# A leaky-score graph attention layer: sums read out bank by bank, shift rows turned earlier, row maxima placed earlier

## The diff under test

The copy of the sums is cut into four instructions, one for each bank, each waiting for its own bank's last product, and each bank of the next chunk waits for its own copy alone. The shift rows of the next chunk are turned at five steps before its start, ahead of that step's products, with that step's scores put behind the products; their copy by ScalarE moves from two steps before the chunk to four before it. The 24 row maxima of the chunks 1 to 3 are placed at steps 0 to 7, then 8, 9, 11, 12, 14, 15, 17, 18, then 20 to 34 in twos; before they stood at 0 to 11, 16 to 30 in twos and 32 to 38 in twos.

```diff
--- before.py
+++ after.py
@@ -1001,9 +1001,11 @@
         s2_out, span_ok, near_ok = sem("l2_s2_spread"), sem("l2_span"), sem("l2_near")
         nearest_ok, pool_step, shift_ok = sem("l2_nearest"), sem("l2_pool_step"), sem("l2_shift_cols")
         rows_ok, shifts_kept = sem("l2_rows_turned"), sem("l2_shifts_kept")
-        MAX_AT = {**{j: j for j in range(12)}, **{16 + 2 * i: 12 + i for i in range(8)},
-                  **{32 + 2 * i: 20 + i for i in range(4)}}
+        MAX_AT = {**{i: i for i in range(8)}, **{8 + 3 * i // 2: 8 + i for i in range(8)},
+                  **{20 + 2 * i: 16 + i for i in range(8)}}
         TAKE_AT, ELU_AT = 2, (4, 7, 10, 13)
+        ROWS_AHEAD = 5
+        bank_done = sem("l2_bank_done")
 
         def l2_consts(pool):
             nc.gpsimd.memset(key_cols, 0.0).then_inc(l2c, 1)
@@ -1059,7 +1061,7 @@
             def rows(c):
                 pe.wait_ge(shift_ok, c + 1)
                 if c:
-                    pe.wait_ge(A.sim, c * T - 1)
+                    pe.wait_ge(A.sim, c * T - ROWS_AHEAD + 2)
                 else:
                     pe.wait_ge(near_ok, 1)
                 into = psum[:, 4, :].bitcast(BF16)
@@ -1073,6 +1075,8 @@
                     pe.wait_ge(shifts_kept, c + 1)
                 if n >= 2:
                     pe.wait_ge(A.sim, n - 1)
+                if (n + ROWS_AHEAD - 3) % T == 0 and n + ROWS_AHEAD - 3 < NT:
+                    pe.wait_ge(shifts_kept, (n + ROWS_AHEAD - 3) // T + 1)
                 over, fifth = psum[:, 4 + 2 * (n % 2), :], psum[:, 5 + 2 * (n % 2), :]
                 where = no_edge_T[:, j, CH * c:CH * c + CH]
                 pe.matmul(over, keys_over[0:ROWS, P * j:P * j + P], shifts[0:ROWS, CH * c:CH * c + CH], start=True,
@@ -1084,14 +1088,16 @@
             def sums(n):
                 c, j = n // T, n % T
                 pe.wait_ge(A.lo, n + 1)
-                if j == 0 and c:
-                    pe.wait_ge(A.taken, c)
                 e = probs_hl[n % 4]
                 for t in range(TC):
+                    if j == 0 and c:
+                        pe.wait_ge(A.taken, TC * (c - 1) + t + 1)
                     o = psum[:, t, 0:D + 1]
                     pe.matmul(o, e[:, 0, P * t:P * t + P], G[:, j, 0, 0:D + 1], start=(j == 0), stop=False)
                     pe.matmul(o, e[:, 0, P * t:P * t + P], G[:, j, 1, 0:D + 1], start=False, stop=False)
                     last = pe.matmul(o, e[:, 1, P * t:P * t + P], G[:, j, 0, 0:D + 1], start=False, stop=(j == T - 1))
+                    if j == T - 1 and t < TC - 1:
+                        last.then_inc(bank_done, 1)
                 last.then_inc(A.summed, 1)
 
             rows(0)
@@ -1100,11 +1106,14 @@
             scores(1)
             scores(2)
             for n in range(NT):
-                if n + 3 < NT:
-                    if (n + 3) % T == 0:
-                        rows((n + 3) // T)
+                turn_rows = (n + ROWS_AHEAD) % T == 0 and n + ROWS_AHEAD < NT
+                if turn_rows:
+                    rows((n + ROWS_AHEAD) // T)
+                elif n + 3 < NT:
                     scores(n + 3)
                 sums(n)
+                if turn_rows:
+                    scores(n + 3)
 
         def l2_scalar(act):
             A = A2
@@ -1120,10 +1129,14 @@
                 act.activation(shifts[0:ROWS, CH * c:CH * c + CH], bank[0:ROWS, 0:CH], ACT.Copy).then_inc(shifts_kept, 1)
 
             def take(c):
-                act.wait_ge(A.summed, c * T + T)
                 if c:
                     act.wait_ge(A.ep, c * TC * 2)
-                act.activation(sums2, psum[:, 0:TC, 0:D + 1], ACT.Copy).then_inc(A.taken, 1)
+                for t in range(TC):
+                    if t < TC - 1:
+                        act.wait_ge(bank_done, c * (TC - 1) + t + 1)
+                    else:
+                        act.wait_ge(A.summed, c * T + T)
+                    act.activation(sums2[:, t], psum[:, t, 0:D + 1], ACT.Copy).then_inc(A.taken, 1)
 
             def elu(i):
                 act.wait_ge(A.ep, 2 * i + 2)
@@ -1155,8 +1168,8 @@
                     act.wait_ge(A.summed, n - 3)
                 act.activation(probs_hl[n % 4][:, 0], logit[n % 3], ACT.Exp).then_inc(A.hi, 1)
                 if n + 2 < NT:
-                    if (n + 2) % T == 0:
-                        rows_kept((n + 2) // T)
+                    if (n + ROWS_AHEAD - 1) % T == 0 and n + ROWS_AHEAD - 1 < NT:
+                        rows_kept((n + ROWS_AHEAD - 1) // T)
                     over(n + 2)
                 if c and j in ELU_AT:
                     elu((c - 1) * TC + ELU_AT.index(j))
@@ -1226,7 +1239,7 @@
             def rates(i):
                 b = i % 2
                 if i % TC == 0:
-                    dve.wait_ge(A.taken, i // TC + 1)
+                    dve.wait_ge(A.taken, i + TC)
                 dve.reciprocal(tiny[:, 2 + b:3 + b], sums2[:, i % TC, D:D + 1]).then_inc(A.ep, 1)
                 dve.wait_ge(A.ep, 2 * i + 1)
                 if i >= 2:
```

## The computation

```python
h = features @ W
s1 = h @ attn[:256, 0]
s2 = h @ attn[256:, 0]
e = leaky_relu(s1[:, None] + s2[None, :], negative_slope=0.2)
e = where(adjacency > 0, e, -9e15)
attention = softmax(e, axis=1)
return elu(attention @ h)
```

## The kernel as it stood

| what | value |
|---|---|
| time, median of 3 runs | 1086.17 us (1085.42 to 1087.39) |
| the profiled execution: its time, its span | 1098.84 us, 1097.1 us |
| TensorE matmul, VectorE, ScalarE busy, share of the span | 81%, 77%, 64% |
| granted TensorE clock, 518 to 530 us | 0.96 |
| 530 to 542 us | 0.61 |
| 542 to 566 us | 1.00 |
| 566 to 578 us | 0.86 |
| 578 to 614 us | 1.00 |
| 614 to 626 us | 0.51 |
| 626 to 638 us | 0.63 |
| 638 to 662 us | 1.00 |

### Profiler output for the unedited kernel

How to read it: one execution, slowest core, us unless ns; L and a number is a source line. 1 busy time by engine, 2 the same in 40 slices (tenths; PEclk the granted TensorE clock), 3 DMA queues, 4 the chain that set the end, 5 groups by cost and what they waited for, 6 DMA issues and landing times.

```text
span 1097.1 us, 22528 instructions
## 1 busy us (share of the span) xinstructions
PE 890.1 (81%) x8352; PEld 598.3 (55%) x8352; DVE 842.5 (77%) x1576; ACT 699.5 (64%) x822; POOL 165.7 (15%) x275
## 2 busy tenths in 40 slices
PE   2547999999689884469889896768888888888985
PEld 2446566666447563325445454416665666656665
DVE  3977678888645666677697466489999999999993
ACT  3965766666430103336577575468889899898893
POOL 1024000000338935003101002000100000000101
PEclk9567999999899996859899698969999999999999
DMA  9900000000000000000000003980000000000000
GB/s 349 409 7 1 1 1 1 0 1 1 10 1 1 1 1 1 1 1 1 1 1 1 1 1 115 254 178 2 17 14 10 10 10 19 10 10 10 11 21 11
DMA packets 24927, 40.95 MB, mean 37 GB/s; under 512 B 2080, under 2 KB 21792, under 8 KB 22816
## 3 DMA queue, kind: packets, MB, share of 16 engines
q1 hardware_dynamic: 20272, 35.92, 10.3%
q10 hardware_dynamic: 4592, 4.20, 1.2%
HBM read 31.72 MB, written 8.39 MB: 37 GB/s over the span
## 4 chain that ended last, share of the span: by engine, by line
issue 35%; PE 18%; POOL 7%; DVE 7%; ACT 3%; DMA 0%; SPq 0%; POOLq 0%; ACTq 0%; DVEq 0%
PE psum L430 3%; PE psum L1092 2%; PE psum L1093 2%; PE psum L1094 2%; PE psum L1078 2%; PE psum L1082 2%; POOL arena L961 2%; DVE arena L1206 1%; PE psum L1080 1%; POOL arena L963 1%; POOL arena L964 1%; POOL arena L960 1%; POOL arena L1597 1%; PE psum L409 1%; DVE arena L1219 1%
## 5 line engine op out<-in xcount | busy, mean ns | idle before, releaser
L1558 ACT ACTIVATE arena<-arena,row_min 128x2048 fp8e4<-128x2048 f32 x128 | 253.5, 1996 | 38.0 <-DVE row_min L1521 36.6
L1460 PE MATMUL psum<-arena 128*128 128x512 f16 x512 | 153.4, 407 | 55.7 <-DVE row_min L1521 43.0
L1521 DVE CUSTOM_DVE_ANT_0 arena<-psum,arena,row_min 128x1024 f32<-128x1024 f32 x128 | 163.7, 1281 | 1.8 <-PE psum L1460 0.8
L1521 DVE CUSTOM_DVE_ANT_0 arena<-psum,arena 128x1024 f32<-128x1024 f32 x128 | 155.9, 1220 | 9.2 <-PE psum L1460 6.4
L1473 PEld LDWEIGHTS psum<-head_bit,arena 128*128 128x128 fp8e4 x2048 | 117.0, 98 | 18.0 <-issue 14.5
L1473 PE MATMUL psum<-head_bit,arena 128*128 128x128 bf16 x2048 | 125.2, 219 | 1.9 <-issue 1.7
L1483 PEld LDWEIGHTS psum<-arena 128*128 128x128 fp8e4 x2048 | 78.8, 100 | 42.2 <-issue 33.8
L615 PE MATMUL psum<-arena 128*128 128x512 f16 (+1 forms) x384 | 92.9, 379 | 1.0 <-POOLq L142 1.0
L1460 PEld LDWEIGHTS psum<-arena 128*128 (+1 forms) x512 | 38.9, 100 | 98.3 <-issue 42.9
L1483 PE MATMUL psum<-arena 128*128 128x64 f16 x2048 | 85.3, 196 | 5.7 <-DVE arena L1530 4.7
L1092 PE MATMUL psum<-arena 128*128 128x257 f16 x256 | 77.1, 301 | 7.9 <-ACT arena L1126 6.6
(11 more groups left out here) (228 smaller groups left out, 1772.7 us busy)
## 6 DMA issues: line engine op xcount, KB each, us to landing
arena<-adj SPq DMA_DIRECT2D x16, 1024.0 KB, 7.5
qk_rows<-arena SPq DMA_DIRECT2D x16, 256.0 KB, 4.2
arena<-qk_rows SPq DMA_DIRECT2D x12, 256.0 KB, 5.7
arena<-qk_rows SPq DMA_DIRECT2D x4, 768.0 KB, 12.7
arena<-x ACTq DMA_DIRECT2D x1, 2048.0 KB, 26.3
x_save<-arena SPq DMA_DIRECT2D x1, 2048.0 KB, 7.3
arena<-qk_rows SPq DMA_DIRECT2D x16, 128.0 KB, 5.3
arena<-x_save SPq DMA_DIRECT2D x16, 128.0 KB, 2.0
```

Of the source, the lines that this page charges most:

```text
L1460: last = pe.matmul(psum[:, 2 * buf + c, :], q4[:, h, bass.ds(n * P, P)], k4[:, h, HB * q + CH * c:HB * q + CH * c + CH], start=True, stop= ...
L1521: dve.tensor_tensor_reduce(ms[h % 4][:, q], psum[:, 2 * buf:2 * buf + 2, :].rearrange("p a b -> p (a b)"), m3[par][:, HB * q:HB * q + HB], ...
L1558: act.activation(picks[par][:, h].rearrange("p (a b) -> p a b", a=2), ms[h % 4], ACT.Sign, bias=row_min[:, 1, h:h + 1], scale=-1.0, satura ...
```

## Measured

The kernel now needs 1.1% less time.

The changed kernel takes 1076.51 us, the median of 8 runs (1074.29 to 1082.15), against 1088.56 us of the kernel before, run 8 times beside it (1085.42 to 1094.7): 12.05 us less. The ratio is 0.9892, with a 95% interval of 0.9862 to 0.9922. The profiled executions are further apart, with spans of 1097.1 and 1079.1 us; the profiled one of before (1098.84 us) is longer than all the timed ones, so differences of the two traces are larger than those of the times. Ratios leave out runs that took over 1.5% more than the fastest run of the same kernel; medians count all runs.

The account below looks back on a forecast made before the run. TensorE was taken to bound the changed stage in most steps, idling at chunk boundaries. A direct sum of 5.8 us and 6 us from the clock led to the forecast of 1074 us, range 1063 to 1083.

Parts of the forecast that it names:

- The wait of a chunk's first scores for the copied shift rows goes: At chunk boundaries: turning the rows five steps ahead hides their copy behind a step's products, removing 3.4 us in three waits.
- A bank's copy takes 0.4 us, so that TensorE restarts 0.6 us earlier at each boundary: Before a chunk's first products: copying 257 columns per bank restarts TensorE about 0.6 us earlier, three times, 1.9 us.
- The last copy gives 0.5 us: At the end of the changed stage: the last copy of the sums, cut by bank, gives another 0.5 us.
- The maxima give nearly nothing: In the stage's steps: the row maxima move into steps with slack and give nearly nothing.
- The direct sum is 5.8 us: In the changed stage: shift rows 3.4, earlier restarts 1.9 and last copy 0.5 us, together 5.8 us.
- The clock gives 6 us more: After the boundary idles: shorter idle of about 1.6 us avoids some falls to half clock, counted as 6 us.
- the 16 us: After the 2.2 us idles: some 34 us run at half clock by the table, costing about 16 us.
- The feared turn to the slow side: Turning step and cut copies leave ScalarE and VectorE late, new idles, longer clock falls: 1092 us; chance of slower 0.05.

## Afterwards

### Why the prediction was right, and where its sum was off

The forecast was 1074 us, 12 us less than the 1086.17 us measured till then; the change brought 12.05 us, to 1076.51 us. The main cause is that TensorE idles less at the three chunk boundaries and at the end of the attention. With TensorE kept at the full clock at the boundaries of both kernels, by useless matmuls in their idle stretches, the 64 steps and the end of the stage took 7.2 us less with the change: this is the direct part. (The whole kernels took 1071.6 and 1080.4 us, 8.8 us apart, on two chips.) What comes on top is the clock, granted at half speed for a while after some of these idles.

- *The wait of a chunk's first scores for the copied shift rows goes (3.4 us).* Right: it was 3.4 us in three waits and is gone from TensorE's waits. With only the rows and the maxima moved, the kernel took 0.45% less (ratio 0.9955, 0.9920 to 0.9991).
- *A bank's copy takes 0.4 us, so that TensorE restarts 0.6 us earlier at each boundary (1.9 us).* Right: a piece took 0.39 us (median of 16), the idle went from 2.21 to 1.57, 1.63 and 1.57 us, and the total from 6.6 to 4.8 us.
- *The last copy gives 0.5 us.* Right: from the last matmul's end to VectorE's next step 0.46 us in place of 1.10 us.
- *The maxima give nearly nothing.* Too small: 1.4 us. With the maxima alone put back the kernel took 1078.85 us, 2.3 us more than with all of the change, within overlapping intervals, so the times do not settle it; but two stretches of its trace at the full clock were 0.65 and 0.78 us longer than with the maxima early, and TensorE's waits for the copy and for VectorE were 2.0 us longer.
- *The direct sum is 5.8 us.* Too small by 1.4 us: 7.2 us with the clock kept at full, about what the maxima gave. TensorE's waits agree: those for VectorE went from 4.2 us (2.7 + 1.5) to 2.5 us (1.3 + 1.2), which the sum had not counted; those for ScalarE, with the useless matmuls counted in (33 of 512 columns before and 18 after, about 0.21 us apart), went from 9.4 to 4.4 us; the end gave 0.6 us: 7.3 us.
- *The clock gives 6 us more.* The mechanism was right, the size less sure. Filling both idles of the kernel before with useless matmuls, with no wait shortened, took 8 us off (ratio 0.9924, 0.9890 to 0.9957; 11 us by the medians), so that is what its falls of the clock at the boundaries cost. The changed kernel still loses 4.9 us to them, or 7 us by the ratios: filling its idle brought it from 1076.5 to 1071.6 us. The change won back the difference, 1.5 us by the ratios and 6 us by the medians; what the direct 7.2 us leave of the measured 12.05 us is 4.9 us, and the runs do not bound it closer.

So the direct part was 1.4 us too small and the clock's part probably a little too large, and the total is right with the two errors partly cancelling. The 6 us were chosen between nothing and 16 us and not added up from falls, so that the total came within 3 us is in part luck. The caution not to count the 16 us was needed: the profiled execution of before, 1098.84 us, was longer than all of its timed runs and spent 34 us at half clock behind its boundaries, while the profiled one of after showed 10 us.

The feared turn to the slow side, that the scores delayed in the turning step and the copy cut in four leave ScalarE and VectorE late, did not come: no wait for the turning step stands in TensorE's list, and the sum of its waits for VectorE fell from 3.5 to 2.4 us.

### What to carry to other kernels

An idle of TensorE can cost twice, once itself and once in the clock after it (here 8 us or more in the kernel before, beside some 10 us of idle). What the second part costs can be measured directly: fill the idle with useless matmuls into a bank that is free and shorten nothing. If the time falls, the clock was part of the price; here the spread of the runs narrowed too, from 10 to 2 us.

A wait for one copy of several banks can be cut by copying and releasing bank by bank, which brings the restart forward at the price of a longer copy (1.19 in place of 1.02 us here). A small chain of transpose, copy and first use can be put several steps ahead, with a step's products between its links; here that took away all of its 3.4 us of waits.

### What the runs showed of the hardware that was not expected

The clock fell after idles much shorter than the idle of 2.2 us that the prediction had seen it fall after, but not always. Behind the wait for the copy it fell in six of six boundaries with 2.2 to 2.3 us of idle (before, and the change with the copy put back into one; both traces are of the longest execution of their kernel beside its timed runs), in two of three with 1.9 us (the change with the maxima put back), in three of six with 1.6 us (two in after, one with the copy cut up alone), and in none of nine with 0.2 to 0.4 us (the three kernels whose idle was filled with useless matmuls). Behind the 1.4 us wait for the shift rows it did not fall in the trace of before, and fell once each in two other kernels (after 1.40 and 1.35 us).

How long it then stayed at half varied too: about 10, 3 and 20 us after the same 2.2 us of idle in the trace of before. So did the start of the stage, which no idle of the boundaries touches: the first ten steps took 22.7 us in five of the eight traces, where the clock rose to full at about 484 to 486 us, and 27.2, 27.2 and 29.0 us in three, where it rose at about 498 to 501 us; before and after are among these three. Stretches inside a fall read 0.50, those outside 1.00; the values between are windows that hold an edge. The Trainium skill, in "TensorE: Matmul & The Clock Gate" (Part 1), states that the gate knows just two levels; the whole windows here agree, with 0.50 and 1.00.
